# Gathering rows by pairs of edge blocks and making edge values four blocks at a time in a GNN kernel

### Which function is being tuned?

```python
def _L1_gnn_ref(h, norm, weight, gate_weight, src, dst, rel_type):
    all_msg = jnp.einsum('nf,rfo->rno', h, weight)            # 16 relations
    msg = all_msg[rel_type, src] * norm
    all_gate = jnp.einsum('nf,rf->rn', h, gate_weight[..., 0])
    gate = jax.nn.sigmoid(all_gate[rel_type, src])[:, None]
    msg = msg * gate
    agg = jax.ops.segment_sum(msg, dst, num_segments=n_nodes)
    return jax.nn.relu(agg)

x = x + _L1_gnn_ref(_layernorm(x, axis=-1), edge_weight1, L1_gnn_weight, L1_gnn_gate_weight, src, dst, edge_type_16)
```

### What does the change do?

The gathers of a slot are asked for in two pairs, each once the two blocks that lay there have been added. The edge values are made for four blocks at a time instead of eight, in steps that run between other blocks than before. Both quads 0 and 1 are made ahead of the first block. ScalarE zeroes the first three tiles of `sums` after the last gates have been sent to the table, no longer ahead of the last square root.

```diff
@@ GpSimd
-            for q in range(QUADS):
-                g.wait_ge(sub_done, m * SUBS + (4 * q + 4))
-                g.sem_inc(quads_asked, 1)
-                for j in range(4):
-                    t = 4 * q + j
+            for pair in range(SUBS // 2):
+                g.wait_ge(sub_done, m * SUBS + (2 * pair + 2))
+                g.sem_inc(pairs_asked, 1)
+                for t in (2 * pair, 2 * pair + 1):
+                    q = t // 4
                     g.indirect_dma_start(
-                        out=ring[:, q % SLOTS, j, :], out_offset=None, in_=node_table[:, :],
+                        out=ring[:, q % SLOTS, t % 4, :], out_offset=None, in_=node_table[:, :],
@@ ScalarE
-        act.activation(sums[:, :, HELD * P:HW], zeros[:, :, 0:WIN], ACT.Copy).then_inc(pads_zero, 1)
-        for tile in range(HELD):
-            zero_sums(tile)
         ln_sqrt(2, CHUNKS - 1)
         for u in (0, 2, 4):
             into_gate_xs(CHUNKS - 1, u)
         gates_to_table(CHUNKS - 1)
+        act.activation(sums[:, :, HELD * P:HW], zeros[:, :, 0:WIN], ACT.Copy).then_inc(pads_zero, 1)
+        for tile in range(HELD):
+            zero_sums(tile)
@@ act_spot
-            act.wait_ge(value_steps, t // 8 * 4 + 4)
+            act.wait_ge(value_steps, t // 4 * 4 + 4)
@@ VectorE
-        def value_step(g8, step):
-            t, hot = 8 * g8, rel_hot[:, g8 % 2, :, :]
-            n = 4 * g8 + step
+        def value_step(q, step):
+            t, hot = 4 * q, rel_hot[:, q % 2, 0:4, :]
+            n = 4 * q + step
             if n:
                 v.wait_ge(value_steps, n)
             if step == 0:
-                (is_equal over relc[:, t:t + 8])
+                (is_equal over relc[:, t:t + 4])
             elif step == 1:
-                for i in range(2):
-                    q = 2 * g8 + i
-                    v.wait_ge(gathered[q % SLOTS], 64 * (q // SLOTS + 1))
-                    ins = v.tensor_tensor(hot[:, 4 * i:4 * i + 4, :], hot[:, 4 * i:4 * i + 4, :],
-                                          ring[:, q % SLOTS, :, D:ROW], ALU.mult)
+                v.wait_ge(gathered[q % SLOTS], 64 * (q // SLOTS + 1))
+                ins = v.tensor_tensor(hot, hot, ring[:, q % SLOTS, :, D:ROW], ALU.mult)
...
-            for step in range(4):
-                value_step(0, step)
+            for q in range(2):
+                for step in range(4):
+                    value_step(q, step)
             values_ready(0)
...
                 add_sums(t, places[t % 8])
-                if t % 8 < 4 and t // 8 + 1 < GROUPS:
-                    value_step(t // 8 + 1, t % 8)
+                if t // 4 + 2 < QUADS:
+                    value_step(t // 4 + 2, t % 4)
                 if t + 4 < SUBS:
-                    if t % 8 == 4:
-                        values_ready(t // 8 + 1)
+                    if t % 4 == 0:
+                        values_ready(t // 4 + 1)
                     if t % 2 == 0:
                         spot(t + 4)
```

More of the change, by code:

```diff
@@ L307, in _build @@
     gathered = [sem(f"gathered{s}") for s in range(SLOTS)]
-    quads_asked = sem("quads_asked")
+    pairs_asked = sem("pairs_asked")
     spot_act, near_steps = sem("spot_act"), sem("near_steps")
@@ L1529, in value_step, with values_ready @@
             if step == 0:
-                ins = v.tensor_tensor(hot, relc[:, t:t + 8].unsqueeze(2).to_broadcast([P, GE, RELS]),
-                                      iota_rel[:, :].unsqueeze(1).to_broadcast([P, GE, RELS]), ALU.is_equal)
+                ins = v.tensor_tensor(hot, relc[:, t:t + 4].unsqueeze(2).to_broadcast([P, 4, RELS]),
+                                      iota_rel[:, :].unsqueeze(1).to_broadcast([P, 4, RELS]), ALU.is_equal)
             elif step == 1:
-                for i in range(2):
-                    q = 2 * g8 + i
-                    v.wait_ge(gathered[q % SLOTS], 64 * (q // SLOTS + 1))
-                    ins = v.tensor_tensor(hot[:, 4 * i:4 * i + 4, :], hot[:, 4 * i:4 * i + 4, :],
-                                          ring[:, q % SLOTS, :, D:ROW], ALU.mult)
+                v.wait_ge(gathered[q % SLOTS], 64 * (q // SLOTS + 1))
+                ins = v.tensor_tensor(hot, hot, ring[:, q % SLOTS, :, D:ROW], ALU.mult)
             elif step == 2:
-                ins = v.tensor_reduce(value[:, t:t + 8], hot, AX_X, ALU.add)
+                ins = v.tensor_reduce(value[:, t:t + 4], hot, AX_X, ALU.add)
             else:
-                ins = v.tensor_tensor(value[:, t:t + 8], value[:, t:t + 8], wgt_flat[:, t:t + 8], ALU.mult)
+                ins = v.tensor_tensor(value[:, t:t + 4], value[:, t:t + 4], wgt_flat[:, t:t + 4], ALU.mult)
             ins.then_inc(value_steps, 1)
-        def values_ready(g8):
-            v.wait_ge(value_steps, 4 * g8 + 4)
+        def values_ready(q):
+            v.wait_ge(value_steps, 4 * q + 4)
         def add_sums(t, place):
```

### What did one profiled run look like?

One profiled execution on the slowest core, in us unless ns is written; L12 is line 12 of the kernel. 1 busy time (PEld: TensorE's weight loads), 2 busy tenths in 40 slices (PEclk: granted clock), 3 DMA queues, 4 the chain that ended last, 5 costly groups with the idle time before them and its releaser, 6 DMA issues.

```text
span 2713.6 us, 31665 instructions
## 1 busy us (share of the span) xinstructions
PE 2276.1 (84%) x10983; PEld 1647.8 (61%) x10983; DVE 1095.6 (40%) x2772; ACT 705.8 (26%) x1276; POOL 946.2 (35%) x1219
## 2 busy tenths in 40 slices
PE   4146777769999999999999996688988889888897
PEld 3102333336545545777777775677877878777676
DVE  6975676671000001234333332444444444443122
ACT  0010111102111000223332333344444444442221
POOL 1298898991111200000000000555555545551200
PEclk9998999999999999899999998799999989998999
DMA  4001111113320323000000011322222323220100
GB/s 98 0 1 49 49 49 49 37 37 111 103 85 29 116 85 100 1 1 11 10 1 10 1 50 44 85 78 76 79 77 77 80 69 81 79 73 1 41 13 25
DMA packets 110246, 139.87 MB, mean 52 GB/s; under 512 B 16114, under 2 KB 95931, under 8 KB 109963
## 3 DMA queue, kind: packets, MB, share of 16 engines
q1 hardware_dynamic: 86842, 79.72, 9.5%
q0 software_dynamic: 19968, 57.96, 7.9%
q10 hardware_dynamic: 3280, 0.21, 0.1%
HBM read 110.69 MB, written 27.16 MB: 51 GB/s over the span
## 4 chain that ended last, share of the span: by engine, by line
PE 58%; DVE 12%; POOL 11%; issue 9%; DMA 6%; ACT 2%; DVEq 1%; SPq 0%; PEld 0%; POOLq 0%; PEldq 0%; ACTq 0%
PE ps L645 22%; POOL hau L552 8%; PE ps L773 6%; PE ps L790 6%; PE ps L813 6%; DMA hau<-node_table,idx_src 5%; PE ps L954 3%; DVE hau L1552 3%; PE ps L838 3%; PE ps L855 3%; PE ps L940 3%; PE ps L665 2%; DVE hbs L1363 2%; PE ps L627 2%; DVE slot L1363 2%
## 5 line engine op out<-in xcount | busy, mean ns | idle before, releaser
L552 POOL DMA_INDIRECT hau<-node_table,idx_src x416 | 395.0, 950 | 1137.0 <-issue 890.4
L855 PE MATMUL ps<-hau 128*128 128x192 f32 x1664 | 361.4, 347 | 119.9 <-DVE hau L1520 77.0
L838 PE MATMUL ps<-hbs,hau 128*128 128x256 f32 x1600 | 422.7, 391 | 0.0
L855 PEld LDWEIGHTS ps<-hau 128*128 128x128 f32 x1664 | 308.1, 203 | 159.8 <-DVE hau L1520 92.8
L492 POOL TENSOR_SCALAR hau<-iota_w,hau 128x128 bf16<-128x128 f32 x472 | 312.5, 679 | 79.0 <-PE ps L627 45.4
L838 PEld LDWEIGHTS ps<-hbs,hau 128*128 128x128 f32 x1600 | 305.7, 197 | 24.7
L627 PE MATMUL ps<-hau 128*128 128x300 bf16 x472 | 136.8, 324 | 166.5 <-DVE slot L1363 64.1
L1552 DVE TENSOR_TENSOR hau<-ps,hau 128x384 f32 x416 | 230.1, 553 | 101.5 <-PE ps L855 83.2
L645 PE MATMUL ps<-slot,hau 128*128 128x512 bf16 (+2 forms) x1200 | 241.4, 355 | 2.1 <-DVE slot L1363 2.1
L1504 DVE SCALAR_TENSOR_TENSOR hbs<-ps,rout,hbs 128x256 f32<-128x256 f32 x200 | 88.9, 480 | 324.1 <-PE ps L773 324.1
L1087 ACT ACTIVATE slot<-ps,bn_t,bn_s 128x640 f32<-128x640 f32 x160 | 141.0, 884 | 271.8 <-PE ps L790 153.5
(11 more groups left out here) (256 smaller groups left out, 2938.0 us busy)
## 6 DMA issues: line engine op xcount, KB each, us to landing
slot<-counts SPq DMA_DIRECT2D x4, 3200.0 KB, 12.5
hbs<-counts SPq DMA_DIRECT2D x3, 3200.0 KB, 13.1
hau<-node_table,idx_src POOLq DMA_INDIRECT x416, 2.8
counts<-slot SPq DMA_DIRECT2D x2, 3200.0 KB, 11.1
counts<-hbs SPq DMA_DIRECT2D x2, 3200.0 KB, 11.3
hbs<-in_x SPq DMA_DIRECT2D x2, 3072.0 KB
counts<-slot SPq DMA_DIRECT2D x2, 2400.0 KB, 9.7
hbs<-counts SPq DMA_DIRECT2D x2, 2400.0 KB, 10.8
```

The source lines that it names most:

```text
L552: g.indirect_dma_start(out=ring[:, q % SLOTS, j, :], out_offset=None, in_=node_table[:, :], in_offset=bass.IndirectOffsetOnAxis(ap=idx_src ...
L838: mm = pe.matmul(ps[:, 4 + tile % 2, 0:D], sums[:, h * RELS + r, p0:p0 + P], rw[h][:, r, :], start=(i == 0), stop=(i == HALVES * RELS - 1))
L855: mm = pe.matmul(ps[:, t % 4, h * MW:(h + 1) * MW], ring[:, q % SLOTS, t % 4, h * P:(h + 1) * P], spots[:, t % MBUF, :], start=True, stop= ...
```

### How long did it take before?

| what | before |
|---|---|
| device time, median of 3 | 2709.3 us |
| the profiled execution: own time, span | 2715.39 us, 2713.6 us |
| busy: TensorE, VectorE, ScalarE, GpSimd | 2276.1, 1095.6, 705.8, 946.2 us |
| indirect DMAs (L552) | 416, mean 950 ns, first at 1688.3 us, last at 2436.3 us |
| issue to landing of one, median | 2.8 us |
| products of blocks (L855), of tiles (L838) | 1664 and 1600 instructions |
| zeroing of the three tiles (L1058) on ScalarE | starts at 1661.57 us, takes 10.62 us |
| table load and square root behind it (L971) | 1.28 and 0.21 us |
| first product of a block, of a tile | 1701.31 us, 1743.48 us |
| last block's product starts | 2455 us |

### What did the forecast say?

The prediction took the round trip of late-requested rows to bound the kernel before, and TensorE after. Gains of 64 us waits, 15 us clock and 18 us start made 97 us, giving 2612 us, between 2594 and 2638 us.

### Did it help?

The changed kernel takes 2580.18 us (median of 4 runs, 2577.93 to 2581.98), the kernel before 2709.95 us (median of 4).

What follows compares the result with a forecast made beforehand.

Steps and rivals of the forecast that it cites:

- The round trip leaves the path and TensorE becomes the bound: Relational layer's edge blocks: VectorE's wait for rows, closing 14.1 us cycles of eight blocks, goes; TensorE bounds at 1.50 us per block.
- the lead of six blocks between the last request and the value step: Edge blocks: a quad's last pair is asked for six blocks ahead, 9 us, against about 5.3 us for gathers and flight.
- ScalarE's share, about 25 us to stay: From first tile product to last block: TensorE's waits left behind tile zeroing (3.6 us) and square roots, about 25 us.
- The clock returned, about 15 us: Same stretch: 3040 instructions, 571 us at full pace against 623 us busy; fewer gaps return about 15 us.
- The start, 18 us: Ahead of the first tile product: 24 blocks bound by GpSimd, earlier square root included, end near 1725 instead of 1743 us.
- The rival, VectorE and ScalarE holding TensorE block by block: Edge blocks: they hold TensorE at each block for the 0.3 us gained; no gain, 2712 us; chance of the same 0.02.
- 64 + 15 + 18 = 97 us: The forecast gain: 64 us of TensorE's waits in the tile-product stretch, 15 of returned clock, 18 ahead of the first tile product.

### Why was the prediction right in direction and too small?

The main cause of the measured 129.8 us: before, VectorE stood inside a value step (the making of the edges' values) until rows had landed that had been asked for too late, and so TensorE stood as well, for 61.9 us, in a stretch in which it is otherwise the busiest engine. After, that wait is gone, TensorE's idle time in the stretch of tile products falls from 89.0 to 12.7 us, and with the gaps gone the granted clock rises from 0.95 to 1.00, so that its busy time falls from 623 to 586 us. The mechanism was forecast; one size in it, the busy time that comes back, was put at less than half of what it measured.

**The round trip leaves the path and TensorE becomes the bound: right.** VectorE's waits for gathered rows fell from 277.9 to 4.5 us; a block and the tile products beside it now follow each other at 1.51 us, where nothing interrupts them.

**What takes it off the path: half told.** The prediction gave the credit to the lead of six blocks between the last request and the value step. With the rows asked for in fours again, and the values made by four in their new place, the kernel took 2581.6 us, within 1.4 us of the whole change, so the pairs are not needed for it. But with values by eight and their lead of two blocks kept, and the requests made in pairs, it took 2595.8 us, 116 us less than the kernel before beside it (2712.2 us). (Both kernels kept the earlier square root, which is worth 3 to 4.5 us.) Either part alone takes the wait for VectorE's matrices away from TensorE. The likely reason is that the cycle of before, 14.1 us, was GpSimd's eight gathers, 10.0 us, plus a flight of 2.8 us, plus a start delayed until a fourth block was added; asking after the second starts the same gathers sooner, and 12.1 us, TensorE's own pace for eight blocks, was only 2 us away. Two remedies of one wait don't add up.

**ScalarE's share, about 25 us to stay: too high.** It was taken as the zeroing of every tile plus a root for each five tiles. Measured 12.7 us: nine waits of 1.26 us behind nine of the 22 zeroed tiles, and two of 0.7 us behind two of the four roots. The other 13 zeroings and two roots held nothing. This is 12 us of the miss.

**The clock returned, about 15 us: the step that failed.** The prediction had in hand that 3040 instructions at full pace are 571 us against 623 us busy, and let only 15 of the 52 come back. The stretch holds 3118 instructions (the column sums of the rows, 80 in all, had been left out), 586 us at that pace, and they took 586: all the 37 us came back. This is 22 us of the miss. About 28 of the 37 us are the clock; about 9 are the edges of the gaps, a cost of their own that the prediction did not have. Ahead of a gap the last products no longer overlap the next ones, behind it the first take 0.92 us instead of 0.81, together 0.28 us for each of 31 gaps, an estimate from the rows. That the gaps had caused the loss is shown by putting idle time back into the changed kernel: with 16 pauses of about 3 us the busy time went from 586 to 608 us and the clock to 0.97 (about 18 us clock, 4 us edges), with 48 pauses of about 1.5 us to 607 us and 0.98 (about 9 us clock, 12 us edges). It is not shown to the last microsecond: neither brought back the 623 us of before, which had gaps of both lengths and three between 4 us and 4.3, and one of 8.2.

**The start, 18 us: right, by 19.2 on the trace**, of which 1.3 came from ahead of the change and are no part of it. The earlier square root was worth 4.3 us by the trace and not 3.1 (3.0 by the prediction's own rows): with the sums zeroed ahead of it again VectorE's wait was 4.58 us instead of 0.27, and the kernel took 2584.7 us, 3 to 4.5 us more, at the edge of what the runs resolve. The prediction counted the 3 us behind the zeroing, but not that the table load of 1.28 us would then run while VectorE was still making the moments.

**The rival, VectorE and ScalarE holding TensorE block by block:** nothing of it. VectorE's busy time rose by 19 us in the stretch, and it waited 226.6 us for TensorE.

The sum was 64 + 15 + 18 = 97 us; measured, 76.3 + 37.1 + 19.2 and 1.6 behind, 134.1 us of the spans, of which the medians show 129.8.

### What carries over to other kernels?

Where an engine is close to being the bound and stands in regular gaps, price their removal twice: the gaps, and the instructions between them at the full-clock pace of the same trace. Here all of that came back, with 11 gaps of at most 1.3 us left. Count all instructions of the stretch for it, not only the two large groups. Short gaps cost busy time too, by their edges: 0.28 us each here. And where two edits shorten the same round trip, ask first how far the next limit lies: here it lay 2 us under the cycle of 14.1, and either edit was enough.

### What did the runs show of the hardware?

The length of TensorE's gaps, more than their sum, went with the loss of granted clock. A gap is counted as followed by a lower clock when a slice of 4 us at its end or next to it shows less than 0.96. In the stretches of tile products of the kernel before and after and of the two with pauses, 3 of 94 gaps under 2 us were followed by one, 5 of 6 from 2.0 to 2.5 us, and 22 of 32 gaps of 2.5 us and more; with 2.8 us it happened in some places and not in others, and the one pause of 2.6 us among the short ones was not followed by one. Behind such a gap the four products of 1.03 us took 1.91 us, about half speed, the lower of its two levels (1.2 and 2.4 GHz). The Trainium skill, "TensorE: Matmul & The Clock Gate", section "A second HAM failure mode: psum-queue depth-cycling", tells of a kernel whose frequent small idle times between groups of matmuls made the clock go back and forth between the two levels, and whose throughput fell by what each fall and return costs. The trace of the kernel before agrees, with 0.57 in the slice behind a gap of 2.80 us, 1.00 in the next, and 0.95 over its stretch. The kernel with 48 pauses of about 1.5 us agrees less: its clock stayed at 0.98.

A gather of 128 rows of 1088 bytes costs GpSimd 1.25 us from one start to the next and lands 2.8 us (median) after its issue, before and after alike; asking for two or for four at a time changed neither (2.8 us in both). The Trainium skill, "DMA: Bandwidth & Descriptors", section "Anatomy of one DMA — SWDGE (gpsimd) path", puts a transfer at about 2.0 us plus its bytes by 436 GB/s, which is 2.3 us for these 139 KB, an estimate by that page; the 2.8 us measured here are longer.
